# Attention of a gated layer: products on 32-row and 32-column parts, scores made by query and by key, feature products in plain fp32

**Trace summary.** One profiled execution on the slowest core, in us unless ns is written; L12 is line 12 of the kernel. 1 busy time (PEld: TensorE's weight loads), 2 busy tenths in 40 slices (PEclk: granted clock), 3 DMA queues, 4 the chain that ended last, 5 costly groups with the idle time before them and its releaser, 6 DMA issues.

```text
span 1261.0 us, 24208 instructions
## 1 busy us (share of the span) xinstructions
PE 1176.4 (93%) x7920; PEld 1072.0 (85%) x7920; DVE 698.1 (55%) x1515; ACT 806.3 (64%) x1447; POOL 711.3 (56%) x653
## 2 busy tenths in 40 slices
PE   6999999999999432999999999999999999999996
PEld 5999999999999312999999999999999999999996
DVE  5999999999998485333333333333333333333332
ACT  5776777677776241666666666666666666666653
POOL 4554465445544015367567577577577577576543
PEclk8999999999999555999999999999999999999999
DMA  2011010111101103244444444344344354354333
GB/s 59 26 35 42 29 45 29 41 41 34 39 20 35 53 7 113 65 87 97 93 87 97 90 89 99 87 92 100 83 92 100 83 95 100 82 93 100 71 34 34
DMA packets 97464, 85.03 MB, mean 67 GB/s; under 512 B 10768, under 2 KB 93328, under 8 KB 97424
## 3 DMA queue, kind: packets, MB, share of 16 engines
q0 software_dynamic: 24576, 33.57, 16.9%
q1 hardware_dynamic: 72848, 50.97, 13.3%
HBM read 59.34 MB, written 25.17 MB: 67 GB/s over the span
## 4 chain that ended last, share of the span: by engine, by line
PE 55%; issue 4%; DVE 3%; POOL 2%; ACT 1%; DMA 0%; POOLq 0%; ACTq 0%
PE out_ps L1216 26%; PE hidden_ps L1208 26%; PE xT_ps L1195 2%; POOL out_x L913 1%; POOL x_rows L902 1%; POOL w_lo L894 0%; DVE top_at L1082 0%; DVE affinity L1084 0%; DVE top L1078 0%; DVE over_e_max L1046 0%; PE hidden_ps L1172 0%; ACT over_n_exp L957 0%; DVE over_e L1048 0%; PE xT_ps L1177 0%; DVE over_n L1067 0%
## 5 line engine op out<-in xcount | busy, mean ns | idle before, releaser
L1120 DVE TENSOR_TENSOR h_lo<-hidden,h_hi 128x512 fp32r<-128x512 f32 x256 | 194.8, 761 | 477.7 <-ACT h_hi L998 477.7
L993 ACT ACTIVATE hidden<-hidden_ps,consts_now 128x512 f32<-128x512 f32 x256 | 176.5, 690 | 209.3 <-PE hidden_ps L1208 205.7
L894 POOL TENSOR_TENSOR w_lo<-w_in,w_hi 128x512 fp32r<-128x512 f32 x128 | 181.6, 1492 | 223.8 <-ACT w_hi L945 223.4
L1216 PE MATMUL out_ps<-w_hi,h_lo 128*128 128x256 f32 x1024 | 290.2, 283 | 0.0
L1216 PE MATMUL out_ps<-w_hi,h_hi 128*128 128x256 f32 x1024 | 289.0, 282 | 0.9 <-DVE h_lo L1120 0.9
L1216 PE MATMUL out_ps<-w_lo,h_hi 128*128 128x256 f32 x1024 | 289.5, 283 | 0.0
L913 POOL DMA_INDIRECT out_x<-o_rows,slot_row x128 | 200.5, 1566 | 62.7 <-issue 33.8
L1208 PE MATMUL hidden_ps<-ex_hi,w_hi 128*128 128x512 f32 x512 | 208.5, 407 | 1.5 <-DVE ex_lo L1114 1.5
L1216 PEld LDWEIGHTS out_ps<-w_hi,h_hi 128*128 128x128 f32 x1024 | 194.9, 190 | 11.7 <-DVE h_lo L1120 1.3
L1216 PEld LDWEIGHTS out_ps<-w_lo,h_hi 128*128 128x128 f32 x1024 | 194.9, 190 | 10.1
L1208 PE MATMUL hidden_ps<-ex_lo,w_hi 128*128 128x512 f32 x512 | 201.9, 394 | 0.0
(11 more groups left out here) (171 smaller groups left out, 2111.1 us busy)
## 6 DMA issues: line engine op xcount, KB each, us to landing
w_in<-in_w SPq DMA_DIRECT2D x256, 128.0 KB, 2.3
x_in<-in_x SPq DMA_DIRECT2D x16, 256.0 KB, 2.9
out_x<-x_out SPq DMA_DIRECT2D x16, 256.0 KB, 2.2
x_scratch<-x SPq DMA_DIRECT2D x32, 128.0 KB, 1.9
b<-in_b SPq DMA_DIRECT2D x16, 128.0 KB, 2.9
x_rows<-x_scratch,slot_row POOLq DMA_INDIRECT x128, 2.8
out_x<-o_rows,slot_row POOLq DMA_INDIRECT x128, 3.8
ctx_in<-in_ctx SPq DMA_DIRECT2D x16, 120.0 KB, 2.7
```

What stands on the lines that cost most here:

```text
L894: pool.tensor_tensor(w_lo[odd][:, m, :], w_in[m % W_RING][:, :], w_hi[odd][:, m, :].bitcast(F32), ALU.subtract).then_inc(w_done, 1)
L993: act.activation(hidden[k % 2][:, :], hidden_ps[k % 2][:, :], ACT.Gelu_apprx_tanh, bias=consts_now[odd][:, r:r + 1]).then_inc(gelu_done, 1)
L1120: dve.tensor_tensor(h_lo[k % 4][:, :], hidden[k % 2][:, :], h_hi[k % 4][:, :].bitcast(F32), ALU.subtract).then_inc(h_done, 1)
L1216: ins = pe.matmul(out_ps[h][t // 2][:, (t % 2) * D:(t % 2) * D + D], x[k % 4][:, t * P:t * P + P], w[odd][:, m, D:2 * D], start=(m == 0 an ...
```

**Timings so far.**

- time, median of 3 runs: 1263.0 us (1261.68 to 1263.58)
- profiled execution: its time / its span: 1262.84 us / 1261.0 us
- instructions in the profile: 24208
- TensorE matmuls busy: 1176.4 us (93%)
- VectorE / ScalarE / GpSimd busy: 55% / 64% / 56%
- TensorE in the chain that ended last: 55%

**Reference program.**

```python
def _feature_map(x, fm_w, fm_b):
    z = jnp.einsum('nshd,ed->nshe', x, fm_w) + fm_b
    return jnp.concatenate([jnp.exp(z), jnp.exp(-z)], axis=-1)
...
v, k, q = (_feature_map(x, fm_w, fm_b) for x in (v, k, q))      # v, k: context; q: layernorm(x)
scores = jnp.einsum('nqhd,nkhd->nhqk', q, k) / jnp.sqrt(jnp.float32(EMBED))
attn = jax.nn.softmax(scores, axis=-1)
out = jnp.einsum('nhql,nlhd->nqhd', attn, v)
out = out.reshape(N, S, HEADS * EXP_DIM)
return out @ fc_w.T + fc_b
...
x = x + jnp.tanh(g_xattn[0]) * _L0_xattn_ref(ctx_1024, ctx_1024, _layernorm(x, axis=-1), ...)
x = x + jnp.tanh(g_ffn[0]) * _L0_ffn_ref(_layernorm(x, axis=-1), ...)    # router, sinkhorn, top 64, 16 experts
```

**Change tried.** The block-diagonal keys, the splits into high and low parts, the transposes of the probabilities and of the attention, and the loop over batches are gone; the code is written out for every step. The products on a head's 32 features are plain fp32 matmuls on 32 of the array's 128 rows. They are made twice: with the query on the partitions, of which only the row maximum is taken, and with the key on the partitions, from which a further matmul subtracts that maximum. The exponent then is already in the layout that the values need; these, and the sums, are made on 32 of the array's columns. The sums' reciprocals go through a scratch tensor in DRAM to be spread over partitions. Three batches are in work at a time, so 22 steps run over 16 batches.

```diff
+ITERATIONS = range(-3, B + 3)
+PAIRS = ((0, 1), (2, 3))
...
-                for n, (q, k) in enumerate(((f_hi, k_hi), (f_hi, k_lo), (f_lo, k_hi))):
-                    ins = pe.matmul(score_ps[s % 2][:, 0:HG * KC], q[p][:, g, t * P:t * P + P], k[p][:, g, :],
-                                    start=(n == 0), stop=(n == 2))
...
+            def key_max(b, c, g):
+                t, f = c // 2, feat[b % NF]
+                for i, j in enumerate(PAIRS[c % 2]):
+                    rows = slice(EXP * j, EXP * j + EXP)
+                    ins = pe.matmul(max_ps[i][:, g * KC:g * KC + KC], f[rows, g, t * P:t * P + P], f[rows, g, N:],
+                                    start=True, stop=True)
...
+            def score(b, q, half):
+                g, f = 2 * (q // 2) + half, feat[b % NF]
+                for i, j in enumerate(PAIRS[q % 2]):
+                    rows = slice(EXP * j, EXP * j + EXP)
+                    pe.matmul(score_ps[i][0:KC, half * N:half * N + N], f[rows, g, N:], f[rows, g, 0:N],
+                              start=True, stop=False)
+
+            def less_max(b, q, half):
+                g = 2 * (q // 2) + half
+                for i, j in enumerate(PAIRS[q % 2]):
+                    rows = slice(EXP * j, EXP * j + EXP)
+                    ins = pe.matmul(score_ps[i][0:KC, half * N:half * N + N], add_max[rows, g, :],
+                                    max_rows[b % 2][rows, :], start=False, stop=True)
...
+            def scores(i, c):
+                bm, bs, q = i + 1, (i if c > 0 else i - 1), (c - 1) % 4
...
+                for g in range(G):
+                    if there(bm):
+                        key_max(bm, c, g)
+                    if there(bs):
+                        if g % 2 == 0:
+                            score(bs, q, g // 2)
+                        else:
+                            less_max(bs, q, g // 2)
...
-                    for n, (m, x) in enumerate(((block_hi, xc_hi), (block_hi, xc_lo), (block_lo, xc_hi))):
-                        ins = pe.matmul(bank[:, 0:N + KC], m[:, w, :], x[:, k, :], start=(n == 0), stop=(n == 2))
+                pe.matmul(bank_a[:, 0:N + KC], block_w[:, w, :], xcT[:, k, :], start=True, stop=True
+                          ).then_inc(a_filled, 1)
...
+            def values(b, h, half):
...
+                for j in range(HG):
+                    rows = slice(EXP * j, EXP * j + EXP)
+                    ins = pe.matmul(value_ps[rows, half * N:half * N + N], v[b % 2][:, g * P + EXP * j:g * P + EXP * j + EXP],
+                                    probT[h][:, j, half * N:half * N + N], start=True, stop=True)
...
+                for t in range(T):
+                    for j in range(HG):
+                        rows = slice(EXP * j, EXP * j + EXP)
+                        ins = pe.matmul(sum_ps[rows, 0:P], sum_into[:, T * g + t, :],
+                                        probT[h][:, j, half * N + t * P:half * N + t * P + P],
+                                        start=(g == 0 and t == 0), stop=(g == G - 1 and t == T - 1))
...
-                        for n, (x, m) in enumerate(((attn_hi, fc_hi), (attn_hi, fc_lo), (attn_lo, fc_hi))):
-                            ins = pe.matmul(bank_b[:, 0:D], x[:, g * P:g * P + P], m[:, g, :],
-                                            start=(g == 0 and n == 0), stop=(g == G - 1 and n == 2))
+                for g in range(G):
+                    ins = pe.matmul(bank_b[:, 0:D], attnT[b % 2][:, g, t * P:t * P + P], fc_w[:, g, :],
+                                    start=(g == 0), stop=(g == G - 1))
...
+            for i in ITERATIONS:
+                for c in QUARTERS:
...
+                    scores(i, c)
...
+                    if c == 1:
+                        if there(i - 1):
+                            values(i - 1, 1, 0)
+                            values(i - 1, 1, 1)
+                        if there(i - 3):
+                            route(i - 3, 0)
+                        if there(i + 2):
+                            features(i + 2, 0)
...
+            def take_max(b, c):                                                     # VectorE
...
+                for i, j in enumerate(PAIRS[c % 2]):
+                    dve.tensor_reduce(neg_max[t][:, j, :], max_ps[i][:, 0:G * KC].rearrange("p (g k) -> p g k", k=KC),
+                                      AX, ALU.max, negate=True).then_inc(max_taken, 1)
...
+            def exponents(b, q):                                                    # ScalarE
...
+                for i, j in enumerate(PAIRS[q % 2]):
+                    act.activation(probT[h][:, j, :], score_ps[i][0:KC, :], ACT.Exp, scale=SCALE).then_inc(exp_done, 1)
```

More of the change, by code:

```diff
@@ L48, in take, with uses, there @@
         return tensor
[L64 to L113, removed]
+QUARTERS = range(4)
+ITERATIONS = range(-3, B + 3)
+A_ORDER = [("maxT", 1, 0, 0), ("cT", 0, 2, 0), ("z", 0, 2, 1), ("maxT", 0, 1, 2), ("z", 1, 2, 2), ("z", 2, 2, 2),
+           ("z", 3, 2, 3)]
+B_ORDER = [("v", 0, 0, 0), ("fc", 1, -3, 0), ("logits", 0, -3, 1), ("fc", 0, -2, 2), ("logits", 1, -3, 3)]
+V_ORDER = [("xnT", 0, 2, 0), ("x2T", 0, -3, 0), ("values", 1, -1, 1), ("x2T", 1, -3, 2), ("values", 0, 0, 3)]
+def uses(order):
+    table = {}
+    for i in ITERATIONS:
+        for step, part, offset, _ in order:
+            if 0 <= i + offset < B:
+                table[step, part, i + offset] = len(table)
+    return table
+A_USE, B_USE, V_USE = uses(A_ORDER), uses(B_ORDER), uses(V_ORDER)
+def there(b):
+    return 0 <= b < B
 def attention(nc, dram, keep, arena):
@@ L242, in store, with load @@
-            def store(b, p):
-                sp.wait_ge(x1_done, T * b + T)
[L244 to L250, removed]
+            def load(b):
+                if b >= NX:
+                    sp.wait_ge(xn_done, b - NX + 1)
+                    sp.wait_ge(x_bias_done, b - NX + 1)
+                    sp.wait_ge(a_filled, A_USE["cT", 0, b - NX] + 1)
+                sp.dma_start(x_in[b % NX][:, :, :], dram["x"][b * N:b * N + N, :].rearrange("(t p) d -> p t d", p=P)
+                             ).then_inc(x_loaded[b % NX], 16)
+                sp.dma_start(ctx_in[b % NX][:, :], dram["ctx"][b * KC:b * KC + KC, :]).then_inc(x_loaded[b % NX], 16)
@@ L255, in _ @@
             sp.dma_start(bias_b[:, :], dram["fm_b"]).then_inc(map_in, 16)
-            load(1, 1)
+            load(1)
+            load(2)
             sp.dma_start(fc_bias[:, :], dram["fc_b"].partition_broadcast(P)).then_inc(weights_in, 16)
-            for i in range(2):
-                sp.dma_start(fc_w[i][:, :, :], dram["fc_wT"][i * D:i * D + D, :].rearrange("(g p) d -> p g d", p=P)
-                             ).then_inc(weights_in, 16)
+            sp.dma_start(fc_w[:, :, :], dram["fc_wT"].rearrange("(g p) d -> p g d", p=P)).then_inc(weights_in, 16)
             sp.dma_start(router_w[:, :, :], dram["gate_queryT"].rearrange("(k p) e -> p k e", p=P)
                          ).then_inc(weights_in, 16)
[L263 to L272, removed]
+            for i in ITERATIONS:
+                if there(i + 5) and i + 5 >= NX:
+                    load(i + 5)
+                if there(i - 3):
+                    store_x1(i - 3)
+                    store_x2(i - 3, 1)
+                if there(i - 1):
+                    spread_recip(i - 1)
+                if there(i - 2):
+                    store_x2(i - 2, 0)
             for p in range(2):
@@ L309, in add_bias @@
                 for t in range(T):
-                    ins = pool.tensor_tensor(x_bias[p][:, t, :], x_in[p][:, t, :], fc_bias[:, :], ALU.add)
+                    ins = pool.tensor_tensor(x_bias[b % NB][:, t, :], x_in[b % NX][:, t, :], fc_bias[:, :], ALU.add)
                 ins.then_inc(x_bias_done, 1)
[L313 to L319, removed]
-                        f[p][:, g, N:].bitcast(F32).rearrange("p (h k) -> p h k", h=1).to_broadcast([P, HG, KC]),
-                        head_mask[:, :].rearrange("p (h k) -> p h k", k=1).to_broadcast([P, HG, KC]),
-                        ALU.mult).then_inc(k_block_done, 1)
@@ L346, in _, with split_max @@
-            over_batches(pool, batch)
-            for t in range(T):
-                inv_std2(B - 1, t)
+            def split_max(b, t):
+                n = T * b + t + 1
+                pool.wait_ge(max_taken, 8 * b + 4 * t + 4)
+                if b >= 1:
+                    pool.wait_ge(a_filled, A_USE["maxT", t, b - 1] + 1)
+                pool.tensor_copy(max_parts[t][:, :, 0:G].bitcast(F32R), neg_max[t][:, :, :]).then_inc(max_hi_done, 1)
+                pool.wait_ge(max_hi_done, n)
+                pool.tensor_tensor(max_parts[t][:, :, G:2 * G], neg_max[t][:, :, :], max_parts[t][:, :, 0:G],
+                                   ALU.subtract).then_inc(max_split, 1)
@@ new lines, in normalise @@
+            def normalise(b):
+                pool.wait_ge(recip_in[b % 2], 16 * HG * (b // 2 + 1))
+                if b >= 2:
```

(186 more changed lines are left out.)

577 lines of the change are left out of this document (208 added, 369 removed).

**After the run.** Faster: a run takes 4.2% less time than it did.

The kernel takes 1211.55 us (median of 4 runs, 1210.12 to 1212.96) against 1263.29 us for the kernel before (median of 4 runs): a ratio of 0.9582, 95% interval 0.9546 to 0.9617, or 51.7 us less. The profiled execution has a span of 1210.9 us; attention's last matmul starts at 376.46 us, where it started at 424.58 us before.

A forecast was written before the change was run, and what follows sets the result against it. The prediction took attention as bound by TensorE, with VectorE close behind. From 1263 us it took 66 for sixteen faster batches and added 22 for filling and draining the pipeline: 1219 us, range 1170 to 1275.

The forecast's parts named there:

- What bounds attention: Attention before the change: TensorE paces it, busy 49.6 of 50 us, a batch taking 24.6 us; VectorE, busy 46.6, close behind.
- The sum per batch: Attention after the change: parts 8.4 to 11.2 us, whole-array work 9.5 and waits 1.5, taken as 20.5 us a batch.
- the products on parts: Attention's maxima, scores, subtraction, values and sums: 33.6 us a batch one by one, 8.4 to 11.2 with overlap 3 to 4.
- the cost of one part: One part's instruction on 128 columns: about 0.25 us in the warm-up, half at full clock, about 1 ns a column.
- Whole-array work: Attention per batch: features about 2.9 us, projection 4, router 0.8, transposes 1.8, together 9.5.
- Waits: Attention per batch: 1.5 us added because each bank of results now has one copy.
- the term of 66 us for 16 batches: Attention's pace: sixteen batches gain 16 x 4.1 = 66 us.
- Start and end: Attention's pipeline of 22 steps: filling and draining costs perhaps 22 us more than before.
- The two mis-sized terms: Attention: the 66 us gained over sixteen batches, and the 22 us added for filling and draining the pipeline.
- The plain feature products: Attention's features, counted at about 2.9 us a batch within the whole-array work, with the splits removed.
- The strongest way to a slower kernel: Attention: mixed products let only two parts overlap, a batch some 28 us, kernel about 1340 us; chance of slower 0.17.
- the forecast's own costs: Attention's products on parts one by one, per batch: maxima 7.7 us, scores 8, subtraction 1.9, values and sums 16.

**Why the prediction was right.**

The kernel became 51.7 us faster, 1263.29 to 1211.55; 1219 was forecast.

- **What bounds attention.** The forecast took TensorE as the engine that paces the kernel before, with VectorE, 93% busy, close behind. That held. With 3.7 us of VectorE's work taken off each batch and TensorE's left as it was, a batch went from 24.8 to 24.1 us and the kernel from 1264.2 to 1250.3 us, with TensorE busy 50.0 of 50 us. VectorE's relief can thus explain some 14 of the 51.7 us: with TensorE busy all the time, more relief alone has nothing left to give in the pace. Behind the change VectorE and ScalarE are busy 10.6 and 10.5 us a batch, where the forecast estimated 12, and off the path, as forecast.
- **The main cause.** Products on four 32-row or four 32-column parts run at once, and so a batch's attention costs TensorE 19.6 us instead of 24.8, although it passes many more instructions. The maxima, scores and subtractions on row parts are 5.2 us of it, where the block-diagonal scores alone took 5.5; they pay because the exponent now comes out in the layout that the values need, so that the transposes of the probabilities and of the attention, 4.4 us a batch, are gone. The values and sums on column parts take 3.9 us, where the values, with a column of ones for the sums, took 7.0. Plain features and projection cost 1.3 us more, other transposes 0.7 and waits 0.6. This split is read from the starts of the matmuls; no run took the pieces apart. That the parts have to run at once is shown by order alone: with the same matmuls on row parts issued part by part, the row products of a quarter of a batch took 2.91 us instead of 1.30 and the kernel 1364.06 us, an estimated 45 us of it by a lower granted clock; with those on column parts issued part by part, a batch's values and sums took 8.96 us instead of 3.9 and the kernel 1289.04 us. Either order loses more than the whole gain.
- **The sum per batch.** Forecast for the products on parts: 33.6 us if done one by one, 8.4 to 11.2 with an overlap of 3 to 4; measured 9.1. The forecast took the cost of one part as half of what the warm-up of the kernel before showed: sixteen instructions of 128 columns on four column parts passed in 1.01 us there, and pass in 0.43 in the steady stretch. Whole-array work: 9.5 forecast, 9.8 measured. Waits: 1.5 forecast, 0.76 measured. A batch came to 19.6 us where 20.5 was forecast, and from 24.8 instead of 24.6, so the term of 66 us for 16 batches was too small: 16 x 5.2 gives 83 us.
- **Start and end.** Forecast: 22 us more for a pipeline of 22 steps. Measured: 83 less 51.7 leaves about 31. By the marks in the trace, up to the turning of batch 0's keys the start is 24.5 us longer, and behind that of the last batch's keys the end is 13.0; quicker first and last steps give some of it back. What the forecast did not see is TensorE's pace in the start: a feature product lasts 1.62 us until 55 us and 0.90 from 60 us on. Up to then TensorE waits 0.76 us for ScalarE behind nearly every feature product, and the warm-up products of the kernel before are gone. With unused products in those waits and ahead of the first feature product, the kernel took 1197.01 us; which of the two counts was not separated. So 14.5 of the 31 us hang on TensorE's level, and only some 17 are left for depth and waits: the forecast of 22 was near for a reason that was in part another. The two mis-sized terms are 17 and 9 us off, and their errors cancel in part. That the time came out within 8 us of the forecast is to that extent luck; the mechanism and the direction are not.
- **The plain feature products.** The forecast gave them no gain. Alone in the kernel before they took it from 1264.6 to 1259.5 us, 2.6 of the 5 us by a shorter start; the pace of a batch stayed within 0.1 us. TensorE's extra 0.47 us in features and the scores behind them was made up by 0.4 us less elsewhere.
- **The strongest way to a slower kernel** was that only two parts would overlap when row, column and whole-array products alternate, at about 1340 us. It did not occur: products on parts took 9.1 us a batch, an overlap of 3.7 by the forecast's own costs. The kernel comes near that time only when the issue order keeps the row parts apart (1364.06 us).

The Trainium skill, on the page "TensorE: Matmul & The Clock Gate", Part 3 (packing small matmuls), gives a measured speedup of 3.07 for four row parts of 32 rows at 512 moving columns. The runs here, at 120 to 256 columns, agree in kind: by the forecast's estimated costs one by one, 33.6 us against 9.1 is 3.7 times for rows and columns together, and against the same matmuls issued part by part, which still overlap in part, those on row parts gain 2.2 times and those on column parts 2.3.

**What to carry to other kernels.**

Where a product uses 32 of the array's rows or columns, put four of them on four parts, and interleave the parts in the issue order: order alone was worth 77 us (columns) to 152 us (rows, with the clock) here. Compare starts in the timeline, since durations overlap. When a pipeline gets deeper, look at the pace of the slow start as well as at its length: here TensorE, with its warm-up gone and a wait of 0.76 us behind nearly every feature product, stayed at its lower level until about 60 us, and unused products ahead of the first feature product and in the waits gave 14.5 us.

**What the runs showed of the hardware.**

- The granted clock reads 1.00 for the first 50 us of the kernel after, yet the same feature product lasts 1.62 us there and 0.90 us later (its next neighbour starts 1.55 us behind it, and later 0.83). That is the pace of the lower of TensorE's two levels (1.2 and 2.4 GHz). The trace's clock record begins only at about 60 us, and the view shows 1.00 where it has none, so here only the durations and starts show the level.
- With row parts issued one after another the granted clock fell, to 0.73 between 100 and 150 us and 0.93 in the steady stretch, although TensorE was busy 47.6 and 48.5 of 50 us. In the kernel after, which issues the same products on four row parts at once and is busy 47.7 to 48.5 of 50 us, it read 1.00 in the same stretches, and also with the column parts issued one after another (48.5 of 50 us). Why the level falls was not tried further.
- In the kernel after, the last two subtractions of a quarter start at 201.19 us and the products on column parts at 201.59: 0.40 us, where neighbouring row products start 0.01 to 0.2 us apart. Passing from row parts to another use of the array may cost some 0.3 us each time, or the last products on row parts may themselves take that long; no run separated the two.
